# An AdaLN product with a quantized feed-forward layer: y kept or computed again, on 64x64 quarters of the array

## What was changed

- No y goes to DRAM. SBUF has 48 slots in place of 44, and y of 17 pairs (16 at the end and one at step 2 of the second stage) is only reduced in the first stage. It is computed a second time in the second stage, from the x that is loaded again for the output, and rounded straight from PSUM.
- y is computed on four 64x64 quarters of the array: 32 matmuls of 64 columns for a pair in place of 8 of 128 columns. x is the stationary operand in both. The moving matrix has no zero blocks any more, and the two batches of a pair land in different PSUM banks; ScalarE's copy puts them in order.
- The condition matrices come in the order of their use from the host, in one load. The feed-forward weight comes transposed from the host; TensorE's transposes, and ScalarE's and VectorE's part in them, are gone, and GpSimd does both rounding and clipping.
- The bias is loaded with a broadcast over the partitions in place of a matmul.
- In the second stage VectorE's order is finish, clip, add bias, in place of clip, add bias, finish; pairs are loaded again in another order.

The core of the diff:

```diff
-SLOTS = 44
-LAG = 3
-
-
-def adaln_ffn_kernel(nc: bass.Bass, x, cond, cond_w, ffn_w, ffn_b, out):
+SLOTS = 48
...
-    IN_RING = range(LAST, LAST + 4)
-    spilled = [p for p in range(LAST) if (p % 4 == 2 if p < 24 else p % 2 == 0)]
-    kept = [p for p in range(PAIRS - 2) if p not in spilled and p not in IN_RING]
-    N_SPILL = len(spilled)
+    late = [p for p in range(48) if p % 3 == 2] + [PAIRS - 3]
+    kept = [p for p in range(LAST) if p not in late]
     assert len(kept) == SLOTS - RING
...
-    order = [62, 63, 60, 61, 56, 57, 58, 59] + [p for p in kept if p < LAST] + spilled
-    FIRST_BACK = PAIRS - N_SPILL
-
-    def after_store(j):
-
-        return 5 * j // 2
+    order = [62, 63, 61, 56, 57, 58, 59, 60] + kept + late[:-1]
+    FIRST_LATE = PAIRS - len(late) + 1
+    late_steps = [2] + list(range(FIRST_LATE, PAIRS))
 
     def x_slot2(n):
 
-        return order[n] % RING if n < 4 else y_slot2(n - 2)
-
-    def y_slot2(n):
-        return x_slot2(after_store(n - FIRST_BACK)) if n >= FIRST_BACK else y_slot(order[n])
-
-
-    W_AT = SLOTS - OC - 1
+        if n < 3:
+            return order[n] % RING
+        if n == 3:
+            return y_slot(order[n])
+        if n == 4:
+            return x_slot2(0)
+        return x_slot2(n - 16) if n >= FIRST_LATE else y_slot(order[n - 1])
+
+    def slot_freed(n):
+
+        return 0 if n == 4 else n - 16
+
+    def xback_count(n):
+
+        return n // RING + (n % RING >= 3)
+
+    def copies_to(p):
+
+        return sum(q not in late for q in range(p + 1))
+
+
+    W_AT = SLOTS - TC
     W_SCALE_AT = 30
-
-    def w_turn_at(c):
-
-        return 37 + c + c // 3
+    W_QUANT_AT = 36
+
+    def w_turn_at(k):
+
+        return W_QUANT_AT + k + k // 2
...
+        y_tiles = ps_y[:, :, :].rearrange("p b (h c d) -> p b h c d", h=2, c=TC)
...
-            def spill(p):
-                sp.wait_ge(s_ycopy, 2 + p + 1)
-                j = spilled.index(p)
-                sp.dma_start(y_dram[j * P:(j + 1) * P, :], slots[:, p % RING, :]).then_inc(s_spill[p % RING], 16)
-
-            def spills_in(p):
-
-                return sum(q % RING == p % RING for q in spilled if q <= p)
...
-            for p in range(LAST + LAG):
-                if p < LAST and p not in spilled:
-                    sp.wait_ge(s_y, RING + p + 1)
-                    load_x(p + RING)
-                if p - 1 in spilled:
-                    spill(p - 1)
-                if p - LAG in spilled:
-                    sp.wait_ge(s_yred, 2 + p - LAG + 1)
-                    sp.wait_ge(s_spill[(p - LAG) % RING], 16 * spills_in(p - LAG))
-                    load_x(p - LAG + RING)
-                if p % 3 == 0 and p // 3 < OC:
+            for p in range(LAST):
+                sp.wait_ge(s_y, RING + p + 1)
+                load_x(p + RING)
+                if p % 3 == 0 and p // 3 < TC:
                     c = p // 3
-                    sp.dma_start(w_raw(c), ffn_w[c * P:(c + 1) * P, :]).then_inc(s_wload[c], 16)
+                    sp.dma_start(w_raw(c), ffn_wt[c * P:(c + 1) * P, :]).then_inc(s_wload[c], 16)
+                if p == 3 * TC:
+                    sp.dma_start(bias[:, :], ffn_b.rearrange("(a o) -> a o", a=1).broadcast_to([P, O])
+                                 ).then_inc(s_bias, 16)
 
             def load_again(n):
...
-            def y_back(j):
-                m = after_store(j)
-                sp.wait_ge(s_stored[m % RING], 16 * (m // RING + 1))
-                sp.dma_start(slots[:, x_slot2(m), :], y_dram[j * P:(j + 1) * P, :]).then_inc(s_yback[j % 4], 16)
-
-            for n in range(PAIRS - 1):
-                if 4 <= n + 4 < PAIRS:
-                    load_again(n + 4)
+            store(0)
+            load_again(3)
+            store(1)
+            load_again(4)
+            for n in range(2, PAIRS - 1):
+                if n + 3 < FIRST_LATE:
+                    load_again(n + 3)
+                elif n + 5 < PAIRS:
+                    if n + 3 == FIRST_LATE:
+                        load_again(n + 3)
+                        load_again(n + 4)
+                    load_again(n + 5)
...
+            def select_pair(q, idx, at, wait):
+                pool.wait_ge(s_y, wait)
+                for h in range(2):
+                    last = pool.tensor_copy(w_sel[h * C:(h + 1) * C, at, :],
+                                            w_all[h * C:(h + 1) * C, bass.ds(idx[2 * q + h], 1), :]
+                                            .rearrange("p a d -> p (a d)"))
+                last.then_inc(s_sel, 1)
...
+            for p in range(W_QUANT_AT, PAIRS):
+                if p % 2 == 0:
+                    idx = conditions(p)
+                select_pair(p % 2, idx, p % SELS, RING - SELS + p + 1)
+                for c in range(TC):
+                    if w_turn_at(c) == p:
+                        pool.wait_ge(s_sel, p + 1)
+                        pool.tensor_scalar(w_int(c), w_raw(c), scal[:, 0:1], -Q_MAX, ALU.mult, ALU.max
+                                           ).then_inc(s_wint, 1)
+                        pool.wait_ge(s_wint, c + 1)
+                    if w_turn_at(TC + c) == p:
+                        pool.wait_ge(s_sel, p + 1)
+                        pool.tensor_scalar(w_qt[:, c, :], w_int(c), Q_MAX, 0.0, ALU.min, ALU.add).then_inc(s_wqt, 1)
+                        pool.wait_ge(s_wqt, c + 1)
+            for k, n in enumerate(late_steps):
+                p = order[n]
+                idx = conditions(p // 2 * 2)
+                select_pair(p % 2, idx, k % SELS, RING - SELS + PAIRS + k + 1)
...
-            def turn_w(c):
-                pe.wait_ge(s_wclip, c + 1)
-                pe.wait_ge(s_wqt, c + 1)
-                for t in range(TC):
-                    last = pe.matmul(ps_o[:, c % 2, t * P:(t + 1) * P], w_q(c)[:, t * P:(t + 1) * P],
-                                     ident16, start=True, stop=True)
-                last.then_inc(s_wtr, 1)
-
-            def y_of(p):
+            def y_of(slot, k, buf):
+
+                pe.wait_ge(s_sel, k + 1)
+                for c in range(TC):
+                    for g in range(2):
+                        for h in range(2):
+                            rows = slice(h * C, (h + 1) * C)
+                            t_half, ts = slice(g * C, (g + 1) * C), slice(c * P + g * C, c * P + (g + 1) * C)
+                            last = pe.matmul(y_tiles[t_half, buf, h, c, :], slots[rows, slot, ts],
+                                             w_sel[rows, k % SELS, :], start=True, stop=True,
+                                             tile_position=(h * C, g * C))
+                last.then_inc(s_y, 1)
+
+            def first_y(p):
                 pe.wait_ge(s_xload[p % RING], (p // RING + 1) * 16)
-                pe.wait_ge(s_sel, p + 1)
-                pe.wait_ge(s_ycopy, p + 1)
-                for c in range(TC):
-                    last = pe.matmul(ps_y[:, p % 2, c * P:(c + 1) * P], slots[:, p % RING, c * P:(c + 1) * P],
-                                     w_sel[:, p % SELS, :], start=True, stop=True)
-                last.then_inc(s_y, 1)
+                if p >= 2:
+                    if p - 2 in late:
+                        pe.wait_ge(s_yred, p - 2 + 1)
+                    else:
+                        pe.wait_ge(s_ycopy, copies_to(p - 2))
+                y_of(p % RING, p, p % 2)
+
+            def late_y(n):
+                if n >= FIRST_LATE:
+                    pe.wait_ge(s_xback[n % RING], 16 * xback_count(n))
+                pe.wait_ge(s_round, n - 1)
+                y_of(x_slot2(n), PAIRS + late_steps.index(n), n % 2)
 
             for p in range(PAIRS):
                 if p == W_SCALE_AT:
-                    pe.wait_ge(s_bias, 1)
                     transpose_max(0)
                 if p == W_SCALE_AT + 1:
                     broadcast_scales(0)
-                for c in range(OC):
-                    if w_turn_at(c) == p:
-                        turn_w(c)
-                y_of(p)
-            pe.wait_ge(s_wqt, 2 + OC)
+                first_y(p)
...
-            with pe.Fori(0, TURNS - 1) as turn:
+            for r in range(RING):
+                if r + 1 == 2:
+                    late_y(2)
+                product(0, r)
+            with pe.Fori(1, FIRST_LATE // RING - 1) as turn:
                 for r in range(RING):
                     product(turn, r)
-            for r in range(RING - 1):
-                product(TURNS - 1, r)
+            for n in range(FIRST_LATE - RING, PAIRS - 1):
+                if n + 1 >= FIRST_LATE:
+                    late_y(n + 1)
+                product(n // RING, n % RING)
...
-                act.dma_start(w_all[h * C:(h + 1) * C, :, :], cond_w.rearrange("k c d -> c k d")
+            act.dma_start(w_all[:, :, :], cond_w.rearrange("p (k d) -> p k d", k=NCOND)).then_inc(s_wcond, 16)
...
             act.wait_ge(s_scal, 2)
             for n in range(PAIRS):
-                if n < 2:
```

(200 more changed lines are left out.)

6 lines of the change are left out of this document (1 added, 5 removed).

## The program it belongs to

```python
W = weights[condition]
y = jnp.einsum('bct,bcd->bdt', x, W)
input_scale = jnp.maximum(jnp.max(jnp.abs(y)) / 448.0, 1e-12)
y_q = jnp.round(jnp.clip(y / input_scale, -448.0, 448.0))
weight_scale = jnp.maximum(jnp.max(jnp.abs(weight)) / 448.0, 1e-12)
weight_q = jnp.round(jnp.clip(weight / weight_scale, -448.0, 448.0))
out = x + jnp.einsum('bsi,oi->bso', y_q, weight_q) * (input_scale * weight_scale) + bias
```

## Where the time went without the edit

| | us |
|---|---|
| time, median of 3 runs | 396.05 (395.44 to 397.85) |
| profiled execution, time | 395.39 |
| profiled execution, span | 393.6 |
| PE busy | 353.4 (90%) |
| the 1024 products (L327), PE busy | 222.9 |
| condition weights (`w_all`), from issue to landing | 14.9 |
| VectorE busy | 269.6 (69%) |
| ScalarE busy | 146.4 (37%) |
| DMA | 126.61 MB, mean 322 GB/s |

### Its profile

One profiled execution on the slowest core, in us unless ns is written; L12 is line 12 of the kernel. 1 busy time (PEld: TensorE's weight loads), 2 busy tenths in 40 slices (PEclk: granted clock), 3 DMA queues, 4 the chain that ended last, 5 costly groups with the idle time before them and its releaser, 6 DMA issues.

```text
span 393.6 us, 5707 instructions
## 1 busy us (share of the span) xinstructions
PE 353.4 (90%) x2122; PEld 224.4 (57%) x2122; DVE 269.6 (69%) x286; ACT 146.4 (37%) x136; POOL 41.3 (10%) x147
## 2 busy tenths in 40 slices
PE   1299878879799897599999999999999999999996
PEld 0099778868799897444444444444444444444442
DVE  0037775747566564667787777788777788888885
ACT  1135444434577544222333333233333233333320
POOL 1022211115542221000000000000000000000000
PEclk9999999999999999889999999999999999999999
DMA  7649999899999996019999999999999999999994
GB/s 262 218 160 338 329 353 411 307 356 361 329 334 343 380 363 234 2 47 304 364 346 401 343 363 358 366 361 360 382 353 385 357 345 386 335 391 359 368 329 181
DMA packets 36806, 126.61 MB, mean 322 GB/s; under 512 B 5938, under 2 KB 5939, under 8 KB 36788
## 3 DMA queue, kind: packets, MB, share of 16 engines
q1 hardware_dynamic: 34706, 125.85, 88.3%
q10 hardware_dynamic: 2082, 0.52, 0.6%
HBM read 81.27 MB, written 45.09 MB: 321 GB/s over the span
## 4 chain that ended last, share of the span: by engine, by line
PE 73%; DMA 21%; issue 2%; DVE 1%; SPq 1%; ACT 1%; DVEq 0%
PE ps_o L327 57%; PE ps_y L307 15%; DMA y_dram<-slots 11%; DMA slots<-in_x 9%; DMA slots<-in_ffn_b 1%; PE ps_o L282 1%; SPq L159 1%; PE ps_o L298 0%; ACT slots L366 0%; DVE y_max L423 0%; ACT x_q L381 0%; PE ps_o L292 0%; DVE slots L465 0%; DVE x_q L452 0%; DVE scal_row L405 0%
## 5 line engine op out<-in xcount | busy, mean ns | idle before, releaser
L327 PE MATMUL ps_o<-w_qt,x_q 128*128 128x512 f16 x1024 | 222.9, 381 | 2.0 <-DVE x_q L452 2.0
L327 PEld LDWEIGHTS ps_o<-w_qt,x_q 128*128 128x128 f16 x1024 | 100.6, 98 | 124.0 <-issue 4.5
L307 PE MATMUL ps_y<-w_sel,slots 128*128 128x128 f32 x1024 | 123.0, 280 | 24.1 <-DMA slots<-in_x 16.2
L307 PEld LDWEIGHTS ps_y<-w_sel,slots 128*128 128x128 f32 x1024 | 118.5, 195 | 28.9 <-DMA slots<-in_x 19.5
L381 ACT ACTIVATE x_q<-slots,scal 128x1024 int16<-128x1024 f32 x62 | 71.2, 1148 | 145.8 <-PE ps_o L327 145.8
L423 DVE TENSOR_REDUCE y_max<-slots 128x1 f32<-128x1024 f32 x62 | 75.2, 1219 | 64.4 <-ACT slots L366 64.2
L465 DVE SCALAR_TENSOR_TENSOR slots<-ps_o,scal,slots 128x1024 f32<-128x1024 f32 (+1 forms) x65 | 82.4, 1268 | 46.8 <-PE ps_o L327 46.8
L366 ACT ACTIVATE slots<-ps_y 128x1024 f32<-128x1024 f32 x62 | 63.5, 1024 | 75.5 <-PE ps_y L307 75.5
L459 DVE TENSOR_TENSOR slots<-slots,bias 128x1024 f32<-128x1024 f32 x64 | 78.0, 1219 | 0.0
L241 POOL COPY w_sel<-w_all 64x64 f32 x128 | 30.4, 237 | 112.3 <-PE ps_y L307 92.2
L452 DVE TENSOR_SCALAR x_q<-x_q 128x1024 f16<-128x1024 int16 x64 | 27.0, 421 | 1.3 <-ACT x_q L381 1.3
(11 more groups left out here) (24 smaller groups left out, 10.2 us busy)
## 6 DMA issues: line engine op xcount, KB each, us to landing
slots<-in_x SPq DMA_DIRECT2D x124, 512.0 KB, 5.8
out<-slots SPq DMA_DIRECT2D x63, 512.0 KB, 6.6
y_dram<-slots SPq DMA_DIRECT2D x22, 512.0 KB, 7.4
slots<-y_dram SPq DMA_DIRECT2D x22, 512.0 KB, 7.3
slots<-in_ffn_w SPq DMA_DIRECT2D x8, 512.0 KB, 6.6
w_all<-in_cond_w ACTq DMA_DIRECT2D x2, 256.0 KB, 14.9
out<-slots SPq DMA_DIRECT2D x2, 256.0 KB, 2.1
slots<-in_cond ACTq DMA_DIRECT2D x1, 0.5 KB
```

The source lines that it names most:

```text
L307: last = pe.matmul(ps_y[:, p % 2, c * P:(c + 1) * P], slots[:, p % RING, c * P:(c + 1) * P], w_sel[:, p % SELS, :], start=True, stop=True)
L327: return pe.matmul(ps_o[:, buf, half_out], x_q[:, buf, c * P:(c + 1) * P].bitcast(F16), w_qt[:, c, half_out], start=(c == 0), stop=(c == T ...
```

## Forecast, written ahead of the run

The first stage was taken as bound by data movement if TensorE keeps up, the second by TensorE alone. First stage 114, scales 5.4, products 226.3 and 17 y 20 give 366 us, plus 2 from span to time: 368 us, range 357 to 393.

## On the chip

Run time went up by 10.2%.

The changed kernel takes 436.83 us (436.01 to 437.72); the kernel before took 396.2 us on the same chip. The ratio is 1.102 (95% interval 1.098 to 1.106): slower by 10%, where 368 us was forecast. The profiled execution took 436.9 us, with a span of 435.3 us. Times here are medians of all executions, while ratios compare executions in the fast state alone; the difference is largest for the kernel before beside the first four experiments (395.6 us over all, about 391 us over the fast ones) and for the kernel with half the instructions (374.9 and 372.0 us).

A forecast was written before the change was run, and what follows sets the result against it.

The forecast's parts named there:

- The end of the first stage, near 112 us, if TensorE keeps up: First stage: about 37 MB left to move takes 103 us at 359 GB/s, so the last y ends near 112 us.
- the 114 us that the sum uses: First stage's term in the forecast sum, beside the 112 us given for the last y.
- Whether TensorE keeps up: First stage: condition on the 112 us end; at 1.85 us a pair TensorE bounds it, adding 31 us.
- The price of one y: A pair on quarters: 0.95 us if fully overlapped, 1.85 us if only two overlap; estimate 1.2 us.
- The second stage, 226.3 + 20 us: From the first product to the span's end: 226.3 us as before, plus 20 us for 17 y on TensorE.
- The start: First stage: most of the wait before y, which began at 19.65 us, is removed; 8 us used.
- Full overlap: All quarters run side by side: about 0.95 us a pair, about 361 us for the kernel.
- The way to a slower kernel: Quarters or their weight loads run one after the other: 3.5 us a pair, about 525 us; slower 0.13.
- Removing the spill: First stage: 22 stores of y to DRAM, 512 KB each, go away: 11.5 MB, 32 us at 359 GB/s.

The follow-up runs named there:

- the first four experiments: Edits of the changed kernel: mult and add on GpSimd (412.52 us); y on two halves (504.97 us); both (502.07 us); y on the whole array (431.92 us).

## Review

### Why the prediction was wrong

The main cause of the slower kernel is the supply of instructions to TensorE. A pair of y on quarters takes 64 weight loads and 64 matmuls, 128 instructions, where it took 32. They arrive in blocks of 16 KB, one for two pairs, and a block took 5.0 us while x streamed in and 3.7 to 4.0 us with the DMA engines idle. TensorE stopped when a block was used up and went on 2.3 to 2.8 us after the packet with the next one. So the first stage ran at 2.27 us a pair even with GpSimd's operations made fast, though the same y takes 1.09 us where 3.56 us of products stand between two of them. With half the instructions (each y matmul streams its 64 columns twice and every second one is left out, so the columns streamed are unchanged and half of y is a copy) the kernel went from 412.5 to 374.9 us. The Trainium skill (Runtime: NRT & Kernel Launch, Instruction fetch mechanics) describes blocks of 16 KiB with 256 instructions that the sequencer fetches ahead by itself; the trace agrees, with 46 packets for 0.75 MB and a gap about every 128 pairs of load and matmul. It calls the cost of crossing a block mostly hidden; here TensorE had 53.8 us of idle called "issue" in the first stage of the kernel with mult and add on GpSimd, most of it such gaps.

The second cause is GpSimd. Its operations on the weight with max or min took 3.70 and 3.63 us, and with mult and add on the same tiles, which leaves the weight's clip out, 1.12 and 1.04 us. They stand in one queue with the copies that each y waits for, and cost 24.3 us (436.8 to 412.5 us).

The points of the forecast, one by one:

- *The end of the first stage, near 112 us, if TensorE keeps up.* This is the step that failed. The last y ended at 177.9 us, because the forecast priced the data (37 MB at 359 GB/s) and the array, and neither the instructions nor what else GpSimd had to do. The term was 66 us too small (64 us by the 114 us that the sum uses, 2 us more without a reason). The two edits together, fast operators on GpSimd and half the instructions, took 62 us off the time (436.8 to 374.9 us), and y then ended at 115.7 us. That this is so near the 112 us forecast is in part luck: the data came at 408 GB/s up to 60 us, not 359, and behind that the DMA engines were only 0.72 busy, at 259 GB/s.
- *Whether TensorE keeps up.* It was the whole question, and was answered only from the array's throughput. The page of before has 11 instruction packets for 0.18 MB and does not show a price. The diff showed the factor of four in matmuls.
- *The price of one y, 1.2 us as a guess between 0.95 and 1.85 us.* It was 1.09 us, and 17 of them 18.5 us where 20 were forecast. That holds only in the second stage: a price read off one stage does not hold in another where the instructions come denser.
- *The second stage, 226.3 + 20 us.* Measured 250.8 us, 4.5 us more. The y were 1.5 us cheaper, the products' busy time grew by 3.7 us, and the first of the last sixteen y waited 2.4 us for x and took 0.9 us longer than the others, all to about 1 us.
- *The start.* y began at 9.1 us in place of 19.65 us, near the 8 us used.
- *The bounds of the range.* Full overlap was put at 361 us, but the sum's own terms give 364 us with 0.95 us a pair; the 2 us between 112 and 114 are left out there. It changes nothing in the outcome, which lay above the range.
- *The way to a slower kernel.* It had the quarters one after the other at 3.5 us a pair, 525 us. Quarters overlapped. Two halves of 64x128 ran at 3.42 us a pair, the pace forecast for no overlap, and the kernel took 505 us. The Trainium skill (TensorEngine Tiling (Array Packing), Key Properties) says that tiles load and multiply in parallel; the trace agrees for the 64x64 quarters (17 ns a record) and shows no gain from it for the 64x128 halves as they were written here (107 ns, beside 111 ns for a record on the whole array).
- *Removing the spill.* It was worth less than the 32 us of its stores suggested. With the whole array and with mult and add on GpSimd, so without both causes, the kernel took 401.0 us beside 396.5 us for the one before: TensorE was busy all of the time from 20 to 60 us and set the pace, the last y ended at 133.5 us, the first product began at 139.05 in place of 167.3 us, 28 us sooner, and 260.2 us followed it in place of 226.3, 34 us more, of which 17 y at 1.78 us are 30 us.

The two causes overlap, and their sum depends on the order. Taking the quarters back alone gave 431.9 us, only 5 us and by the ratio to the kernel before nothing (1.101 against 1.102), since GpSimd then held the same stretch; taking GpSimd's operators back first gave 24 us and bared the rest.

Two things stay open. After an idle of 2.69 us the granted clock was at its lower level (0.50, 1.2 GHz, from 21.77 to 23 us), and 125 records took 3.40 us; after one of 0.56 us it was 1.00 from 36 to 37.8 us, and 101 records took 1.75 us. The lower level lengthens the block that follows. How much of the 5.0 us of a block under traffic is that, and how much is the x loads in front of the instructions, no run separates. And the kernel with half the instructions also has half the weight loads. That loads are not the limit is read from the second stage, where all of them fit in 1.09 us, and from the blocks that begin at a fixed delay behind the packets, and not from a run of its own.

### What to carry over

Count the instructions of an engine in a stretch beside its work. Here a block of 256 TensorE instructions took 3.7 to 4.0 us with the DMA engines idle, about 15 ns an instruction, and 5 us on average under traffic; a split into smaller tiles that multiplies instructions has to be priced with that, from a stretch that is as dense. Look for gaps whose spacing counts instructions and not tiles of the algorithm. And be wary of giving long operations to an engine that feeds the critical one with small copies: its queue is in order, and here each 3.7 us operation stood on the critical path.

### What was not expected of the hardware

- GpSimd, 128x1024: mult with add 1.12 us (f32 to int16) and 1.04 us (int16 to f16); mult with max 3.70 us and min with add 3.63 us.
- f32 matmuls of 64 columns on four 64x64 quarters: 17 ns a record (64 in 1.09 us). On two 64x128 halves: 107 ns (960 in 102.66 us). On the whole array, 128 columns: 1.78 us a pair of 16 records, 111 ns.
- One block of 16 KB of TensorE instructions took 3.7 to 4.0 us with nothing else on the DMA engines, though its packet takes about 1.1 us; the block's first matmul ran 2.3 to 2.8 us after the packet, idle DMA engines or not.
